# Low parts of the last attention batch moved from VectorE to GpSimd

### What is the reference?

```python
def block(x, c):                                  # x: 4 x 1024 x 512, float32
    sa, ca, ga, sb, cb, gb = split(silu(c) @ wmod)    # ga, gb kept at least 0.25 in size
    h = layernorm(x) * (1 + ca) + sa
    Q, K, V = h @ wq.T + bq, h @ wk.T + bk, h @ wv.T + bv      # 16 heads of 32
    Q, K = elu(Q) + 1, elu(K) + 1
    KV = einsum('bhsd,bhse->bhde', K, V)
    den = einsum('bhsd,bhd->bhs', Q, K.sum(-2))
    att = (Q @ KV) / (den + 1e-8)
    x = x + ga * (att @ wo.T + bo)
    h = layernorm(x) * (1 + cb) + sb
    gate, up = h @ dequant_fp4(gate_up).T             # 1408 inner columns each
    y = (silu(gate) * up) @ dequant_fp4(down).T
    return x + gb * y / rms(y)
```

### What was edited?

On the last batch GpSimd takes the low parts of M and of the scaled queries of both halves, after its last bias additions, and expands the first down weights between the two halves. VectorE keeps the chunks, the reciprocals and the rest. The waits on the two buffers stay.

```diff
@@ attention, gpsimd
             else:
                 add_bias(e, 1)
+                last_lows()
+
+        def last_lows():
+
+            for k in range(KC):
+                pool.wait_ge(last_hi_ready, k + 1)
+                nc.gpsimd.tensor_tensor(m_lo[:, k, :], full[k % 2][:], m_hi[:, k, :].bitcast(F32),
+                                        ALU.subtract).then_inc(m_ready, 1)
+            for j in range(JB):
+                for k in range(KC):
+                    pool.wait_ge(last_hi_ready, (j + 1) * KC + k + 1)
+                    nc.gpsimd.tensor_tensor(qn_lo[:, k, :], full[k % 2][:], qn_hi[:, k, :].bitcast(F32),
+                                            ALU.subtract).then_inc(qn_ready, 1)
+                if j == 0:
+                    then["expand"](0)
@@ attention, vector: split() loses its by_act branch
-            if by_act:
-                dve.wait_ge(last_hi_ready, (0 if j is None else (j + 1) * KC) + k + 1)
-            else:
-                dve.wait_ge(made, count)
-                outs.link(nc.vector.tensor_copy(hi[:, k, :], full[k % 2][:]))
+            dve.wait_ge(made, count)
+            outs.link(nc.vector.tensor_copy(hi[:, k, :], full[k % 2][:]))
@@ attention, vector, leave(e)
                 if j == 0:
                     for t in range(TT):
                         make_m(e, t)
-                        if t > 0:
-                            split(e, None, t - 1, True)
-                        else:
+                        if t == 0:
                             reciprocal(e, 0)
-                    split(e, None, KC - 1, True)
                 for k in range(KC):
                     scale_q(e, j, k)
-                    if k > 0:
-                        split(e, j, k - 1, True)
-                split(e, j, KC - 1, True)
@@ mlp, gpsimd, emit
             if first:
-                expand(0)
                 expand(1)
```

More of the change, by code:

```diff
@@ L656, in scale_q, with split @@
                                     ALU.mult).then_inc(spread_read, 1)
-        def split(e, j, k, by_act):
+        def split(e, j, k):
             if j is None:
@@ L780, in run @@
                             make_m(e, k)
-                            split(e, None, k, False)
+                            split(e, None, k)
                     if t == 2 and e is not None:
@@ L786, in run @@
                         scale_q(e, j, k)
-                        split(e, j, k, False)
+                        split(e, j, k)
                 for k in range(KC):
@@ L794, in run @@
                         scale_q(e, j, k + 2)
-                        split(e, j, k + 2, False)
+                        split(e, j, k + 2)
                 if e is None and j == 0:
@@ L1332, in emit @@
                         store(n - 1)
-        return dict(blocks=lambda: pairs(pool, emit, None))
+        return dict(expand=expand, blocks=lambda: pairs(pool, emit, None))
     def scalar(act):
```

### Where does the old version spend its time?

The page is one execution under the profiler, slowest core; times in us unless marked ns, Lnnn a source line. Parts: engine busy times, 40 slices in busy tenths (PEclk is TensorE's granted clock), DMA queues, the critical chain, the costliest instruction groups (busy, mean ns, idle before and its releaser), DMA issues. The chain is left out here.

```text
span 1130.5 us, 16740 instructions
## 1 busy us (share of the span) xinstructions
PE 1053.6 (93%) x5732; PEld 823.0 (73%) x5732; DVE 822.5 (73%) x1534; ACT 522.6 (46%) x846; POOL 228.2 (20%) x194
## 2 busy tenths in 40 slices
PE   4998899999999999778899999999999999999994
PEld 3756678877887786555677787787877877878883
DVE  5452676767576748988787887877878878878785
ACT  4434442515242422526456546556365564654532
POOL 0000010300120012305341141221322312313122
PEclk9999999999999999889899999999999999999998
DMA  9203201202111015338441012021030210200203
GB/s 364 118 2 113 84 1 38 87 36 80 63 56 43 33 51 139 119 100 153 76 117 38 1 46 77 2 85 38 2 122 1 81 41 1 85 1 4 82 0 122
DMA packets 23068, 76.34 MB, mean 68 GB/s; under 512 B 5573, under 2 KB 6981, under 8 KB 17482
## 3 DMA queue, kind: packets, MB, share of 16 engines
q1 hardware_dynamic: 20152, 60.68, 18.0%
q10 hardware_dynamic: 1826, 7.30, 1.6%
q0 software_dynamic: 1008, 7.34, 1.5%
HBM read 58.46 MB, written 16.86 MB: 67 GB/s over the span
## 5 line engine op out<-in xcount | busy, mean ns | idle before, releaser
L1520 DVE SCALAR_TENSOR_TENSOR acc<-bank,scale,acc 128x512 f32<-128x512 f32 x528 | 369.3, 744 | 114.7 <-PE bank L111 101.5
L111 PE MATMUL bank<-h_hi,gu_w 128*128 128x512 f32 x704 | 285.3, 405 | 13.3 <-ACT h_full L1360 8.1
L111 PE MATMUL bank<-h_lo,gu_w 128*128 128x512 f32 x704 | 278.9, 396 | 0.0
L111 PE MATMUL bank<-down_w,hid_hi 128*128 128x512 f32 x704 | 220.2, 394 | 2.8 <-POOL hid_lo L1327 2.7
L1327 POOL TENSOR_TENSOR hid_lo<-gate,hid_hi 128x512 fp32r<-128x512 f32 x88 | 114.1, 1296 | 389.3 <-ACT hid_hi L1384 389.3
L111 PEld LDWEIGHTS bank<-h_hi,gu_w 128*128 128x128 f32 x704 | 133.7, 190 | 54.3 <-ACT h_full L1360 18.3
L111 PEld LDWEIGHTS bank<-down_w,hid_hi 128*128 128x128 f32 x704 | 132.7, 189 | 35.2 <-issue 3.3
L111 PEld LDWEIGHTS bank<-h_lo,gu_w 128*128 128x128 f32 x704 | 133.7, 190 | 27.0
L111 PE MATMUL bank<-down_w,hid_lo 128*128 128x512 f32 x352 | 137.9, 392 | 0.0
L1384 ACT ACTIVATE hid_hi<-gate 128x512 fp32r<-128x512 f32 x88 | 55.7, 633 | 154.9 <-DVE gate L1503 152.3
L1410 ACT ACTIVATE acc<-bank,scale 128x512 f32<-128x512 f32 x176 | 111.0, 683 | 20.1 <-DVE x L679 13.4
(11 more groups left out here) (156 smaller groups left out, 1672.2 us busy)
## 6 DMA issues: line engine op xcount, KB each, us to landing
raw<-in_gu_down_words SPq DMA_DIRECT2D x88, 96.0 KB, 3.7
x_in<-x_after_attention SPq DMA_DIRECT2D x8, 1028.0 KB, 4.8
x_res<-x_after_attention SPq DMA_DIRECT2D x8, 1028.0 KB, 6.2
x_in<-in_x SPq DMA_DIRECT2D x8, 1024.0 KB, 5.3
x<-in_x SPq DMA_DIRECT2D x8, 1024.0 KB, 5.3
out<-o_sb POOLq DMA_DIRECT2D x7, 1024.0 KB, 9.3
x_after_attention<-x ACTq DMA_DIRECT2D x5, 1028.0 KB, 5.9
wmod_sb<-in_wmod SPq DMA_DIRECT2D x4, 1024.0 KB, 20.4
```

The lines of the kernel that those rows point to most:

```text
L111: last = nc.tensor.matmul(out, stationary, moving, start=start_first and i == 0, stop=stop_last and i == len(parts) - 1)
L1520: nc.vector.scalar_tensor_tensor(acc[s][u][:], part[(2 * g + u) % 4][:], scale[:, u, f, g:g + 1], acc[s][u][:], ALU.mult, ALU.add).then_in ...
```

### How long did it take before?

| what | value |
|---|---|
| time, median of 3 runs | 1130.44 us (1129.81 to 1130.51) |
| profiled execution, its own time / span | 1132.19 us / 1130.5 us |
| TensorE busy (matmul) | 1053.6 us, 93% of the span |
| VectorE busy | 822.5 us, 73% |
| ScalarE busy | 522.6 us, 46% |
| GpSimd busy | 228.2 us, 20% |
| TensorE busy from 455 to 468 us of the span | 9.98 of 13.00 us, granted clock 0.64 |

### What did the forecast say?

The serial hand-over through two `full` buffers, not any engine's total, was taken as the bound. About 10.5 us passed on from the first half, the second half cancelling, gave 1141.0 us, 8 times in 10 between 1137.5 and 1144.0.

### Faster or slower?

New time over old: 1.0098, so slower.

With the change the kernel takes 1143.07 us (median of 4 runs, 1141.95 to 1144.77) against 1130.47 us before (4 runs, 1129.81 to 1132.19): the ratio is 1.0098, 95% interval 1.0073 to 1.0123. It is slower by 12.6 us. The profiled execution took 1141.95 us, with a span of 1140.3 us.

A forecast was written before the change was run, and what follows sets the result against it.

The forecast's parts named there:

- The wait of VectorE: Last batch's attention tail: VectorE stops at its third chunk for about ten us, until GpSimd takes the first low part.
- The first half: Last batch's tail: its last low part ends 10.8 us later, at about 478; about 10.5 us of the shift passes on.
- TensorE, not VectorE, would carry the shift: End of the first half: VectorE, free about two us earlier, had waited 0.67 us for TensorE; about 10.5 us passes on.
- The additions: GpSimd's last bias additions, ahead of the low parts: 4 x 1.30 us with VectorE quiet, ending at about 465.9.
- The stretch from the last low part of the folded matrix to the last of the first half's queries: One scaling of 0.69 us, one copy of 0.63 and four low parts of 1.30, from about 471.2 to about 478.
- The terms of the sum: First half: additions end about 465.9, four low parts about 471.2, then scaling, copy and four low parts about 478.
- All twelve subtractions: Low parts in the last batch's tail: about 0.69 us each on VectorE, 1.30 us each on GpSimd.
- The second half: Last batch's tail: chain about 1 us longer for TensorE, VectorE released about 1 us sooner; they cancel within a microsecond.
- the down expansion between the halves: On GpSimd between the tail's halves: follows VectorE's unpack as before and costs nothing.
- The strongest way to the other side: Bias load lands before the first low part is wanted, GpSimd's queue is clear: about 1127 us; faster by over 0.2%: 0.03.

### Why was the prediction right on the whole, and which term missed?

The main cause of the slowdown is the place of the moved work in GpSimd's program. Its low parts stand behind four bias additions that wait for a DMA, and VectorE may not make its third chunk before the first low part is taken. With the low parts put ahead of those additions, and all twelve still on GpSimd, the kernel took 1132.5 us instead of 1143.07. With every low part left on VectorE, and only the first made to wait for the additions, it took 1138.99 us against 1130.08. So the wait alone makes most of the 12.6 us with no work moved, and most of them go when the order alone is changed.

- The wait of VectorE, forecast at about ten us, was 11.23 us in the trace, and the first low part began 9.95 us later than before, counted from the first chunk. The last low part of the first half ended 10.87 us later, so another 0.92 us came behind the wait: GpSimd's slower work and the hand-over to it, less what was won because no low part ran beside the additions any more (1.92 us with the low parts on VectorE). With every low part on VectorE and only the wait put in, the first low part began 9.94 us later.
- The first half was forecast to end about 10.5 us later. It ended 10.50 us later (40.78 us against 30.28, from the first chunk of the folded matrix). That TensorE, not VectorE, would carry the shift was right too: at the half's last tile VectorE waited 0.71 us for TensorE. That the number was hit so closely is in part luck. The additions took 4.58 us where 5.2 was set down. The stretch from the last low part of the folded matrix to the last of the first half's queries took 7.58 us where the terms gave 6.5; one low part in it took 1.99 us beside VectorE's unpack. The terms of the sum also put the end of the half's last low part at 477.7 us, 10.4 later than before, where the prediction has about 478 and 10.8.
- All twelve subtractions were put at about 0.69 us on VectorE. The four of the first half's queries took 4.7 us together, since they ran beside the additions; the sum did not use that figure.
- The second half was the step that failed. It was said that a longer chain for TensorE and an earlier release of VectorE would cancel to within a microsecond. Both sizes were near: the last low part ended 1.09 us later, and VectorE was free 0.92 us sooner. But the stage took 2.47 us more (26.03 against 23.56), and that is two terms. The first is 0.89 us. VectorE's next work, the layer norm's small operations, ran beside GpSimd's last two low parts and was held up: two operations on 128x4 numbers took 0.89 and 1.24 us, where they took 0.16 each before. That is 1.81 us, it uses up the 0.92, and the first take of an output tile hung on this work of VectorE. With only this half's low parts on GpSimd the same 0.89 us came.
- The second term is 1.54 us: TensorE's granted clock fell between the first and the third output tile (5.38 us against 3.84). GpSimd's low parts are not needed for it, since it came as well with every low part on VectorE and only the wait put in (5.39 us). In the runs with the low parts ahead of the additions and with only the second half's on GpSimd it did not come at that place (3.80 us each), but in the latter it came in the first half (5.38 us against 3.83), where that kernel is as before. At the place in the second half it came after the longer pauses of TensorE, 2.04 and 2.13 us, and not after 1.50, 1.37 or 1.10 us. That is one traced execution of each kernel, and what decides it is not settled by these runs. The prediction had no term for the clock.
- The other moved part, the down expansion between the halves, was said to cost nothing. No run moved it alone; the trace agrees in that before the second half's first low part GpSimd stood idle for 11.06 us, waiting for ScalarE.
- The strongest way to the other side was that the load lands early enough for GpSimd's queue to be clear, and that the kernel then takes about 1127 us. The load did not land early, and the price was wrong too: with the queue clear for the low parts the kernel took 1132.5 against 1130.08 us, an interval of the ratio from 0.9999 to 1.004, so no gain shows.

The sum was short by about what the second half cost: 1141.0 us forecast, 1143.07 measured.

### What carries over to other kernels?

Before work goes to an engine with idle time, look at what stands ahead of it in that engine's program and what that waits for: GpSimd was idle for 26.22 us, but the new work, whose input was ready at 450.99, began at 463.67, behind the additions that ended that idle time. What they wait for can hang on more than the transfer: their load was issued only 5.45 us before they began, when the store ahead of it was done. Where a chain passes through two buffers, the new consumer's start and its time per piece set the chain, and the work taken off the old engine counts for little: VectorE's busy time fell by 6.3 us and the kernel took 12.6 us more. When a stage shifts, forecast also what the freed engine now runs beside and whether TensorE's clock may fall after the pauses that move with it; here that cost 1.54 us.

### What did the runs show of the hardware?

Some VectorE operations with all their operands in SBUF were slowed beside GpSimd. In the changed kernel the two passes of the unpack took 1.70 and 1.92 us beside GpSimd's low parts; later, alone, they took 1.01 and 0.96. The scalings, which read one input from PSUM, took 0.69 us each in the same stretch, as alone. Nor was every operation on SBUF slowed: with the low parts put ahead of the additions, VectorE's statistics of a 128x512 tile took 0.69 us beside the additions, as alone. GpSimd was held up in turn: one low part took 1.99 us beside the unpack, where the median of its group is 1.28. The Trainium skill, "SBUF — State Buffer", section "Who interferes with whom", says that a VectorE instruction with two SBUF inputs contends with a GpSimd instruction that reads SBUF, and that whoever is first makes the other wait. The trace agrees: an addition of two 128x4 inputs took 1.24 us instead of 0.16, about the length of one GpSimd low part. The unpack passes read one tensor each and are no examples of this; what slowed them is not shown by these runs.

GpSimd's subtraction took 1.27 us where VectorE's takes 0.68, a factor of 1.9. The Trainium skill, "GPSIMD Engine Reference", section "Engine selection", puts two-input elementwise work at about half VectorE's speed there, and the trace agrees. In this tail that factor was the small part of the cost.
